# Cross-attention rewritten with 32 private rows per head in the scores by keys

**Profile.** The page is one execution under the profiler, slowest core; times in us unless marked ns, Lnnn a source line. Parts: engine busy times, 40 slices in busy tenths (PEclk is TensorE's granted clock), DMA queues, the critical chain, the costliest instruction groups (busy, mean ns, idle before and its releaser), DMA issues. The chain is left out here.

```text
span 2971.3 us, 60230 instructions
## 1 busy us (share of the span) xinstructions
PE 2821.5 (95%) x20328; PEld 2090.1 (70%) x20328; DVE 2008.0 (68%) x4113; ACT 1687.3 (57%) x4020; POOL 329.2 (11%) x488
## 2 busy tenths in 40 slices
PE   7999999999999999999999994996999999999998
PEld 6888888888888887888888883664555555555554
DVE  5666665666665665666666667777887877788772
ACT  4555655565555555555555552664465656566565
POOL 1101002002002002002002004222111111011100
PEclk9999999999999999999999997998999999999999
DMA  2010000100100100100100000001000000000000
GB/s 73 10 33 6 28 15 5 39 4 5 39 4 5 39 4 7 39 4 6 39 4 8 27 0 15 1 0 34 24 24 2 23 24 1 24 24 23 2 1 23
DMA packets 34769, 51.03 MB, mean 17 GB/s; under 512 B 4200, under 2 KB 31216, under 8 KB 32624
## 3 DMA queue, kind: packets, MB, share of 16 engines
q1 hardware_dynamic: 34672, 49.61, 5.1%
HBM read 26.53 MB, written 14.68 MB: 14 GB/s over the span
## 5 line engine op out<-in xcount | busy, mean ns | idle before, releaser
L636 DVE TENSOR_REDUCE mx<-S 128x1 f32<-128x402 f32 x1024 | 572.5, 572 | 409.6 <-PE S L348 407.5
L532 ACT ACTIVATE prob<-S,negm 128x402 f32<-128x402 f32 (+1 forms) x1024 | 604.6, 594 | 249.2 <-DVE negm L639 247.8
L1375 DVE TENSOR_REDUCE ca_mxc<-ca_mb 128x1 f32<-128x402 f32 x960 | 539.4, 574 | 167.4 <-PE ca_mb L1161 137.7
L439 PE MATMUL tb<-identf,prob 128*128 128x128 f32 (+1 forms) x3328 | 503.4, 274 | 4.8 <-ACT prob L532 4.8
L439 PEld LDWEIGHTS tb<-identf,prob 128*128 128x128 f32 (+1 forms) x3328 | 407.7, 140 | 83.4 <-issue 24.2
L1335 ACT ACTIVATE ca_pT<-ca_st 128x1024 f32<-128x1024 f32 (+1 forms) x416 | 421.6, 1034 | 75.6 <-PE ca_st L1178 75.3
L346 PE MATMUL S<-cTh,qh 128*128 128x402 f32 x1024 | 427.9, 418 | 10.6 <-ACT prob L532 6.6
L540 ACT COPY pT<-tb 128x512 f32<-128x512 f32 (+1 forms) x512 | 215.5, 421 | 380.0 <-PE tb L439 380.0
L645 DVE COPY pT<-tb 128x512 f32<-128x512 f32 x512 | 349.1, 682 | 112.1 <-PE tb L439 112.1
L372 PE MATMUL pO<-pT,V 128*64 128x256 f32 (+1 forms) x3328 | 399.7, 385 | 0.0
L1161 PE MATMUL ca_mb<-ca_KX,ca_QX 128*128 128x402 f32 x960 | 377.5, 409 | 20.4 <-issue 17.8
(11 more groups left out here) (224 smaller groups left out, 3202.8 us busy)
## 6 DMA issues: line engine op xcount, KB each, us to landing
kv_scratch<-kv SPq DMA_DIRECT2D x8, 1664.0 KB, 6.7
ca_kvb<-kv_scratch SPq DMA_DIRECT2D x8, 1664.0 KB, 6.9
Mr<-M SPq DMA_DIRECT2D x64, 128.0 KB, 2.0
ctx_tok<-in_ctx SPq DMA_DIRECT2D x8, 768.0 KB
out<-xs SPq DMA_DIRECT2D x4, 256.0 KB, 2.3
wq_sb<-in_L_xattn_wq SPq DMA_DIRECT2D x1, 512.0 KB, 3.8
wk_sb<-in_L_xattn_wk SPq DMA_DIRECT2D x1, 512.0 KB, 4.6
wv_sb<-in_L_xattn_wv SPq DMA_DIRECT2D x1, 512.0 KB, 5.1
```

Source lines behind the costliest of these rows:

```text
L439: last = nc.tensor.transpose(tb[g % 2][0:w, i * P:(i + 1) * P], prob[:, k % 2, kt * P:kt * P + w], identf[:])
L532: nc.scalar.activation(prob[:, k % 2, c * CH:c * CH + CH - lo], S[:, c, lo:CH], ACT.Exp, bias=negm[:, k % 2:k % 2 + 1], accum_out=dens[:, ...
L636: nc.vector.reduce_max(mx4[:, k % 2, c:c + 1], S[:, c, 0:CH], AX.X).then_inc(mx_c, 1)
L1375: nc.vector.reduce_max(mxc[:, g % 2, qt, j, c:c + 1], bank[:, 0:CH], AX.X).then_inc(c_red, 1)
```

**Starting point.**

- time, median of 3: 2970.8 us (2966.46 to 2970.93)
- span of the profiled execution: 2971.3 us
- TensorE busy, of the span: 2821.5 us (95%)
- VectorE busy: 2008.0 us (68%)
- ScalarE busy: 1687.3 us (57%)
- GpSimd busy: 329.2 us (11%)

**Computes.**

```python
h = _ln(x, ln2_g, ln2_b)
q = (h @ ca_wq + ca_bq).reshape(Bx, Lx, H, HD) * scale
k = (y @ ca_wk + ca_bk).reshape(Bx, Ly, H, HD)
v = (y @ ca_wv + ca_bv).reshape(Bx, Ly, H, HD)
q = _apply_rope(q, cos[:Lx], sin[:Lx])
k = _apply_rope(k, cos[:Ly], sin[:Ly])
a = _attn(q, k, v, causal=False).reshape(Bx, Lx, E)   # softmax(q k^T) v per head
x = x + (a @ ca_wo + ca_bo)
```

**Modification.** A new function takes the place of `layer1_attention` for the cross-attention; it is written out over all 32 steps without a loop on the device. Each head of a step has its own 32 rows: a row for the maximum, high, high and low part, and zeros. The product for the maxima takes all 128 rows, with zeros beside the head in `QM`. The products of keys by queries take the 32 rows of one head. Key tiles are taken by twos; `st[0]` holds heads 0 and 1 of both tiles, `st[1]` heads 2 and 3. The maxima enter through a second turn of the query source ("S").

```diff
--- before.py
+++ after.py
...
+def cross_attention(nc, xs, norm, w, b, q_hi, q_lo, kv_dram, wo, bo, consts, identf):
+
+    name = "ca"
+    TASKS = B * G1
+    KP = (KT + 1) // 2
+    NI = QT * NCH * HG
...
+    ITEMS_AT = [(2, 2, 1)] * 6 + [(2, 0, 0)]
...
+        ksrc = sb("ksrc", [P, 2, KT, 2 * HG, 32])
+        qsrc = sb("qsrc", [P, 2, QT, H1, 32])
+        V = sb("V", [P, 2, KT, 2 * HG, 32])
+        KX = sb("KX", [P, G1, KT * P], F32R)
+        QM = sb("QM", [P, 2, HG, LQ], F32R)
+        QS = sb("QS", [P, 2, LQ], F32R)
+        pT = sb("pT", [P, 2, 2, 1024])
+        mxc = sb("mxc", [P, 2, QT, HG, NCH])
+        OT = sb("OT", [P, LQ])
...
+        st = [ctx.enter_context(nc.psum_tensor(f"{name}_st{i}", [P, 1024], F32)) for i in range(2)]
+        mb = [ctx.enter_context(nc.psum_tensor(f"{name}_mb{i}", [P, 512], F32)) for i in range(2)]
+        pO = ctx.enter_context(nc.psum_tensor(f"{name}_pO", [P, 512], F32))
+        pX = ctx.enter_context(nc.psum_tensor(f"{name}_pX", [P, 512], F32))
...
+            def queries(bb):
+                pool.wait_ge(q_ready, 2 if bb == 0 else 4)
+                if bb >= 2:
+                    pool.wait_ge(x_mm, PX_AT["S", 4 * (bb - 2) + 3] + 1)
+                for lo, part in ((1, q_hi), (1 + HD1, q_lo), (1 + 2 * HD1, q_hi)):
+                    nc.gpsimd.tensor_copy(qsrc[:, bb % 2, :, :, lo:lo + HD1], part[:, bb * QT * D:(bb + 1) * QT * D].bitcast(F32)
+                                          .rearrange("p (t h e) -> p t h e", t=QT, e=HD1))
+                nc.gpsimd.memset(qsrc[:, bb % 2, :, :, 0:1], 0.0).then_inc(q_split, 1)
...
+            def turn_queries(t, what):
+                if not 0 <= t < TASKS:
+                    return
+                fill((what, t))
+                if what == "Q":
+                    pe.wait_ge(q_split, t // G1 + 1)
+                else:
+                    pe.wait_ge(m_neg, t + 1)
+                g = t % G1
+                for qt in range(QT):
+                    last = nc.tensor.transpose(pX[:, qt * P:(qt + 1) * P],
+                                               qsrc[:, t // G1 % 2, qt, HG * g:HG * (g + 1), :].rearrange("p j r -> p (j r)"), identf[:])
+                last.then_inc(x_mm, 1)
+
+            def max_items(t, items):
+                if not 0 <= t < TASKS:
+                    return
+                for m in items:
+                    qt, c, j = m // (NCH * HG), m // HG % NCH, m % HG
+                    at = t * NI + m
+                    if m == 0:
+                        pe.wait_ge(x_act, sum(v[0] not in BY_DVE for v in PX_ORDER[:PX_AT["Q", t] + 1]))
+                    if at >= 2:
+                        pe.wait_ge(m_red, at - 1)
+                    nc.tensor.matmul(mb[m % 2][:, 0:CH], QM[:, t % 2, j, qt * P:(qt + 1) * P],
+                                     KX[:, t % G1, CSTART[c]:CSTART[c] + CH], start=True, stop=True).then_inc(m_mm, 1)
+
+            def key_scores(t, kp, hp):
+                if not 0 <= t < TASKS:
+                    return
+                at = half(t, kp, hp)
+                if kp == 0 and hp == 0:
+                    pe.wait_ge(x_act, sum(v[0] not in BY_DVE for v in PX_ORDER[:PX_AT["S", t] + 1]))
+                if at >= 2:
+                    pe.wait_ge(ex, at - 1)
+                for kk in range(2):
+                    kt = 2 * kp + kk
+                    if kt >= KT:
+                        continue
+                    wd = kw(kt)
+                    for jj in range(2):
+                        rows = slice(64 * hp + 32 * jj, 64 * hp + 32 * jj + 32)
+                        last = nc.tensor.matmul(st[hp][0:wd, jj * 512 + kk * LQ:jj * 512 + (kk + 1) * LQ],
+                                                KX[rows, t % G1, kt * P:kt * P + wd], QS[rows, t % 2, :], start=True, stop=True)
+                last.then_inc(st_mm, 1)
+
+            def values(t, kp):
+                pe.wait_ge(ex, half(t, kp, 1) + 1)
+                if kp == 0:
+                    pe.wait_ge(v_ready, t // 2 + 1)
+                    if t:
+                        pe.wait_ge(o_ev, t)
+                for kk in range(2):
+                    kt = 2 * kp + kk
+                    if kt >= KT:
+                        continue
+                    wd = kw(kt)
+                    for j in range(HG):
+                        at = j % 2 * 512 + kk * LQ
+                        last = nc.tensor.matmul(pO[32 * j:32 * j + 32, 0:LQ], V[0:wd, t // 2 % 2, kt, t % 2 * HG + j, :],
+                                                pT[0:wd, kp % 2 ^ t * KP % 2, j // 2, at:at + LQ], start=kt == 0, stop=kt == KT - 1)
+                last.then_inc(pv, 1)
...
+            for s in range(-3, TASKS):
+                live = s >= 0
+                closes = s >= 1 and (s - 1) % G1 == G1 - 1
+                if s == 0:
+                    key_scores(0, 0, 0)
+                    key_scores(0, 0, 1)
+                for kp in range(KP):
+                    nt, nk = (s, kp + 1) if kp + 1 < KP else (s + 1, 0)
+                    max_items(s + 2, items_of(kp, 0))
+                    if kp == 1 and closes:
+                        turn_output(s - 1)
+                    if kp == 2 and closes:
+                        project_output(s - 1)
+                    if live:
+                        key_scores(nt, nk, 0)
+                    if kp == 0 and s >= 1:
+                        turn_values(s - 1)
+                    max_items(s + 2, items_of(kp, 1))
+                    if live:
+                        key_scores(nt, nk, 1)
+                        values(s, kp)
+                    max_items(s + 2, items_of(kp, 2))
+                    if kp == 0:
+                        turn_queries(s + 1, "S")
+                    if 1 <= kp <= 4:
+                        turn_keys(s + 3, kp - 1)
+                    if kp == 5:
+                        turn_queries(s + 3, "Q")
...
+            def probabilities(t, kp, hp):
+                if not 0 <= t < TASKS:
+                    return
+                act.wait_ge(st_mm, half(t, kp, hp) + 1)
+                ring = kp % 2 ^ t * KP % 2
+                if 2 * kp + 1 < KT:
+                    out, scores = pT[:, ring, hp, :], st[hp][:]
+                else:
+                    out = pT[0:LAST, ring, hp, :].rearrange("p (j q) -> p j q", j=2)[:, :, 0:LQ]
+                    scores = st[hp][0:LAST, :].rearrange("p (j q) -> p j q", j=2)[:, :, 0:LQ]
+                nc.scalar.activation(out, scores, ACT.Exp).then_inc(ex, 1)
+
+            def keys_copy(t, i):
+                if not 0 <= t < TASKS:
+                    return
+                act.wait_ge(x_mm, PX_AT[f"K{i}", t] + 1)
+                lo, hi = TG * i * P, min(TG * (i + 1) * P, LK)
+                nc.scalar.copy(KX[:, t % G1, lo:hi], pX[:, 0:hi - lo]).then_inc(x_act, 1)
+
+            def queries_copy(t):
+                if not 0 <= t < TASKS:
+                    return
+                act.wait_ge(x_mm, PX_AT["Q", t] + 1)
+                for j in range(HG):
+                    rows = slice(32 * j, 32 * j + 32)
+                    last = nc.scalar.copy(QM[rows, t % 2, j, :], pX[rows, 0:LQ])
+                last.then_inc(x_act, 1)
+
+            def shifted_copy(t):
+                if not 0 <= t < TASKS:
+                    return
+                act.wait_ge(x_mm, PX_AT["S", t] + 1)
+                nc.scalar.copy(QS[:, t % 2, :], pX[:, 0:LQ]).then_inc(x_act, 1)
+
+            def values_copy(t):
+                act.wait_ge(pv, (t + 1) * KP)
+                if t:
+                    act.wait_ge(x_mm, PX_AT["O", t - 1] + 1)
+                nc.scalar.copy(OT[:], pO[:, 0:LQ]).then_inc(o_ev, 1)
...
+            def maxima(t, items):
+                if not 0 <= t < TASKS:
+                    return
+                for m in items:
+                    qt, c, j = m // (NCH * HG), m // HG % NCH, m % HG
+                    dve.wait_ge(m_mm, t * NI + m + 1)
+                    nc.vector.reduce_max(mxc[:, t % 2, qt, j, c:c + 1], mb[m % 2][:, 0:CH], AX.X).then_inc(m_red, 1)
+                    if m == NI - 1:
+                        g = t % G1
+                        dve.wait_ge(m_red, (t + 1) * NI)
+                        nc.vector.tensor_reduce(qsrc[:, t // G1 % 2, :, HG * g:HG * (g + 1), 0], mxc[:, t % 2], AX.X, ALU.max,
+                                                negate=True).then_inc(m_neg, 1)
...
@@ -1564,8 +1973,8 @@
             layer1_attention(nc, "sa", xs, (w1("ln1_g"), w1("ln1_b")), [w1("sa_wq"), w1("sa_wk"), w1("sa_wv")],
                              [w1("sa_bq"), w1("sa_bk"), w1("sa_bv")], q_hi, q_lo, kv_all, None, w1("sa_wo"), w1("sa_bo"),
                              QT, P, True, consts, identf, identb, maskq, maskk)
-        layer1_attention(nc, "ca", xs, (w1("ln2_g"), w1("ln2_b")), [w1("ca_wq")], [w1("ca_bq")], q_hi, q_lo, None, kv_dram,
-                         w1("ca_wo"), w1("ca_bo"), KT, LAST, False, consts, identf, identb, maskq, maskk)
```

(240 more changed lines are left out.)

**Forecast.** TensorE was taken to bound the cross-attention, its maximum products waiting for VectorE's reductions: six 4.25 us passes and a 2.2 us one, 27.7, taken as 26.9 us a step; 32 steps at +0.8 give +26 us, 2997 us, range 2930 to 3035.

**Effect.** The edit cost 0.8% of the run time.

| | before | after |
|---|---|---|
| time, median of 4 | 2968.6 us (2961.0 to 2970.9) | 2993.6 us (2989.2 to 2997.9) |
| ratio | | 1.008, 95% interval 1.0057 to 1.0102 |
| span of the profiled execution | 2971.3 us | 2987.4 us |

The change makes the kernel slower, by 25 us between the medians and 16 us between the two profiled executions. The traces can place only the 16 us; where the other 9 us between the medians lie, no trace shows.

What follows compares the result with a forecast made beforehand.

Steps and rivals of the forecast that it cites:

- The loop's back edge: Cross-attention loop, once in four steps: the back edge loses about 4 us of TensorE; unrolling saves about 1 us a step.
- Scores on 32 rows: Score products, four of 256 columns on two row groups: about 0.5 us expected with weight loads, 0.3 if groups overlap.
- Values of two tiles together: Value products in a cross-attention pass: two key tiles together take about 1.0 us; one tile with its switch took 0.57.
- Each pass is bound by the products for the maxima: Cross-attention pass: the fourth maximum product waits for the second reduction over two banks; the chain takes 4.25 us.
- A step takes 26.9 us: Cross-attention: six passes and a short one make 27.7 us, taken as 26.9 for overlap; 32 steps at +0.8 give +26 us.
- The other side: Cross-attention steps: row groups overlap fully, reductions keep ahead; about 24.6 us a step, 2923 us; faster by over 0.2% had 0.35.

**Why the prediction was right, and where its sum was not.**

The time came out at 2993.6 us where 2997 was forecast (2968.6 before), on the right side and in the range. The main cause of the measured outcome is that the rewrite's own work is some 45 us slower than the old work without its loop, and giving up the loop brings only part of it back. The work is slower because the products for the maxima take longer, 1.83 us instead of 1.39 in a pass (two tiles of 128 keys), and because the stage starts up more slowly. With the loop alone written out, the old kernel took 2945.1 us against 2963.0 for before; the profiled executions are 2941.8 us for that and 2987.4 us for the changed kernel. Those 45.6 us are 26.5 us over the 32 steps (from the first to the last copy of a step's output 763.4 and 789.9 us) and 17.6 us in the head of the stage (first load to first copy 91.2 and 108.8 us); the rest lies elsewhere.

Point by point:

- *The loop's back edge is worth about 1 us a step.* Right in the mean: the six steps with the edge took 27 us more than ordinary ones, 0.9 us a step over all; four of them 5.7 to 7.6 us, two only 0.3. The loop written out alone removed this and brought 18 us between medians and 29.5 us between profiled executions.
- *Scores on 32 rows take about 0.5 us, as two of 512 columns did, since each product loads its weights.* The size was near (0.43, before 0.46), the reason only in part: loads on one group of rows do follow its products, but the groups run beside each other. With 128 rows put back alone the kernel took 3016.2 us, slower still: products on four groups of rows overlap fully where they stand side by side (eight in 0.44 us, against 1.01 for the same scores over all rows). The ordinary pass uses two groups at a time, and there the gain is 0.03 us for each half of the scores.
- *Values of two tiles together take about 1.0 us.* Right: 1.00.
- *Each pass is bound by the products for the maxima, which go in pairs with two banks to VectorE: 4.25 us.* The mechanism was near, the links were not. The forecast had two reductions and the turn of the keys (at 0.48 us; it took 0.35) one behind the other. Three reductions (1.69 us) stand in the round, the first left over from the pass before, and the key turn runs beside them; the round sums to 4.05 us and the pass takes 4.05. Moving ScalarE's key copy behind the exponential left it at 4.05 us, so the round over VectorE is enough to hold it. A second round over ScalarE of about the same length was overlooked: with only the products spread over more places of the pass, the scores waited 0.31 us for it and the pass grew to 4.30 us. With both edits together an ordinary pass was 3.93 us at the full clock, against 3.80 for the old order. Of the 0.24 us a pass that the change lost, 0.11 came back with the waits, and 0.13 remains in TensorE's own sequence (the waits may be worth more than 0.11, since the spread order also adds to that sequence): a maximum product beside 32-row scores takes about 0.1 us more (0.38 us, and 0.28 in the same place with 128 rows put back), while scores and values gained 0.2 us together.
- *A step takes 26.9 us, 0.8 more than the average before, and that gives +26 us.* This is the term of the sum that failed. It took the chain of 4.25 us for six passes of a step, where four measured 4.05 us, one 3.88, and two about 3.0. An ordinary step measured 26.0 us, and from the first to the last output the steps took 789.9 us against 789.2: the whole term was +0.7 us. So the ordinary steps' loss of 1.3 us each was paid by the loop's end. The closing of a batch became cheaper too (0.7 us extra instead of 1.9), which the sum had not.
- *The head of the stage* was not in the sum at all, and in the profiled executions it made the whole difference: 16.9 us, where the executions differ by 16.1. The rewrite sends the maximum products of the first two steps over two banks where the old kernel used four; given four, the changed kernel took 2979.8 us, and the stretch from first product to first scores fell from 51.1 to 39.3 us, that of before. Its head was still 8.4 us longer than before, in part at half the clock, in part for reasons that stay open. That the forecast came so near was luck: steps that were taken 25 us too dear in sum made up for a head that was left out, and for the 9 us by which the medians differ more than the profiled executions.
- *The other side, 2923 us if the waits on VectorE vanish:* not reachable in this way. With the products spread and the key copy moved, the full-clock step was 25.9 us, not 24.6: TensorE's own pieces had grown, and new waits of about 0.3 us stood behind the short key tile. That order also lost the clock, and the kernel took 3099.9 us.

**What to carry to other kernels.**

Compare a rewrite with the old code freed of what the rewrite also drops: here a written-out loop, 18 us by itself between medians and 29.5 us between profiled executions, hid a good part of the loss. Products on 32 rows gain only where all four groups of rows stand next to each other in TensorE's order; in halves they gain next to nothing (0.43 us against 0.46) and make the products around them about 0.1 us longer. Before crediting one wait, look for a second round of the same length, and look at the head of a stage, where two banks in place of four took 12 us more for the same 64 products and reductions.

**What the runs showed of the hardware.**

- The granted clock can stay at half with TensorE always at work: 39.92 us busy of 40.00 at 0.53, for the same 207 products that took 26 us at 1.00 in the next step. Two orders of the same products lost it again and again (3134.5 and 3099.9 us), the order of the changed kernel never in its steady part; what tells them apart stays open.
- Two products of 256 columns on each group of 32 rows take 0.43 us on two groups and 0.44 on four. In the single records of such a half (2502.58 us in the changed kernel) the second load of weights on a group starts 0.11 us behind the first product, and the second product 0.12 us behind that load. The Trainium skill, "TensorE: Matmul & The Clock Gate", Part 3 (The mechanism), says that a weight load overlaps a running product only where the groups of rows differ, which agrees with this. It doesn't hold for products over all 128 rows here: with these put back, four loads lie between 2500.61 and 2501.44 us, beside the products of the same rows that start at 2500.79 us, and the four products take 0.25 us each.
- A loop on the device can stop TensorE where it goes back: 4.2 to 4.8 us at four of six back edges, where the instruction queue moved three packets, and almost nothing at the two where it moved none.
